# Attention messages of a graph kernel: two operations of nine tiles a block in place of six of three

**Trace summary.** How to read it: one execution, slowest core, us unless ns; L and a number is a source line. 1 busy time by engine, 2 the same in 40 slices (tenths; PEclk the granted TensorE clock), 3 DMA queues, 4 the chain that set the end, 5 groups by cost and what they waited for, 6 DMA issues and landing times.

```text
span 3735.7 us, 49459 instructions
## 1 busy us (share of the span) xinstructions
PE 2426.7 (65%) x14591; PEld 1740.5 (47%) x14592; DVE 2104.1 (56%) x5733; ACT 729.1 (20%) x1115; POOL 1741.4 (47%) x1837
## 2 busy tenths in 40 slices
PE   5879999999999935555535666662333334545556
PEld 3545666666666534444424444442333233444444
DVE  8985555555555636666646666662233233555555
ACT  5870000000000022332222333320000002222222
POOL 2220000000000057777757777725777776777771
PEclk9989999999999967777767777776666666677778
DMA  2000000000000054444434555532221123444441
GB/s 69 2 1 0 0 0 0 0 0 0 0 0 0 15 173 138 138 137 142 124 113 132 155 155 154 151 87 61 59 58 58 58 62 105 131 131 131 130 124 44
DMA packets 139379, 283.87 MB, mean 76 GB/s; under 512 B 35751, under 2 KB 79123, under 8 KB 139155
## 3 DMA queue, kind: packets, MB, share of 16 engines
q0 software_dynamic: 77760, 204.68, 19.5%
q1 hardware_dynamic: 21947, 52.10, 4.1%
q10 hardware_dynamic: 39520, 25.22, 2.3%
HBM read 255.10 MB, written 27.01 MB: 76 GB/s over the span
## 4 chain that ended last, share of the span: by engine, by line
POOL 29%; DVE 12%; PE 11%; issue 10%; DMA 2%; ACT 1%; ACTq 0%; POOLq 0%; DVEq 0%
POOL t_rows L2163 10%; POOL t_rows L1822 10%; POOL t_rows L2484 9%; PE t_sum_ps L1919 5%; DVE t_onehot L1754 2%; DVE t_rows L1998 2%; PE t_product_ps L1643 1%; PE t_sum_ps L2181 1%; PE t_sum_ps L2535 1%; DVE t_stage L2564 1%; DMA t_rows<-kv_table_b,t_src 1%; DVE t_stage L2559 1%; DMA t_rows<-gat_table,t_src 1%; PE t_small_ps L1889 0%; DVE t_so_far L1973 0%
## 5 line engine op out<-in xcount | busy, mean ns | idle before, releaser
L1038 PE MATMUL hop_ps<-parts,counts 128*128 128x384 bf16 (+1 forms) x6150 | 1003.3, 326 | 2.2 <-DVE parts L1099 2.2
L1822 POOL DMA_INDIRECT t_rows<-gat_table,t_src x880 | 837.4, 952 | 326.8 <-issue 265.0
L1038 PEld LDWEIGHTS hop_ps<-parts,counts 128*128 (+1 forms) x6150 | 603.4, 98 | 402.2 <-issue 10.2
L1919 PE MATMUL t_sum_ps<-t_rows,t_onehot 128*128 128x264 f32 x1760 | 506.0, 457 | 229.0 <-DVE t_rows L1998 228.9
L1919 PEld LDWEIGHTS t_sum_ps<-t_rows,t_onehot 128*128 128x128 f32 x1760 | 400.9, 231 | 317.7 <-issue 213.7
L2163 POOL DMA_INDIRECT t_rows<-rel_table_b,t_rel x440 | 418.3, 951 | 211.3 <-issue 132.3
L2484 POOL DMA_INDIRECT t_rows<-kv_table_b,t_src x440 | 416.0, 945 | 152.7 <-issue 131.6
L1464 POOL IOTA t_node<- 128x1 f32 x1 | 0.1, 131 | 1043.6 <-POOLq L106 1043.6
L2181 PE MATMUL t_sum_ps<-t_rows,t_onehot 128*128 128x128 f32 x880 | 160.4, 367 | 332.0 <-DMA t_rows<-rel_table_b,t_rel 332.0
L2181 PEld LDWEIGHTS t_sum_ps<-t_rows,t_onehot 128*128 128x128 f32 x880 | 156.3, 280 | 340.1 <-issue 340.1
L2514 PE MATMUL t_small_ps<-t_own,t_turned 128*128 128x128 bf16 x1032 | 118.6, 312 | 247.6 <-DVE t_stage L2559 242.0
(11 more groups left out here) (351 smaller groups left out, 2866.2 us busy)
## 6 DMA issues: line engine op xcount, KB each, us to landing
t_dst_wide<-dst_row SPq DMA_DIRECT2D x72, 576.0 KB, 4.3
t_rows<-gat_table,t_src POOLq DMA_INDIRECT x880
rel_table_b<-t_stage ACTq DMA_DIRECT2D x25, 512.0 KB, 3.8
t_rows<-rel_table_b,t_rel POOLq DMA_INDIRECT x440, 2.5
t_rows<-kv_table_b,t_src POOLq DMA_INDIRECT x440, 2.7
gat_table<-t_own ACTq DMA_DIRECT2D x10, 520.0 KB, 8.9
kv_table_b<-t_fresh ACTq DMA_DIRECT2D x5, 512.0 KB, 3.0
out<-x SPq DMA_DIRECT2D x6, 256.0 KB
```

The costliest lines, as they stand in the source:

```text
L1038: last = nc.tensor.matmul(ps[bank][0:m, 0:PARTS * D], counts[:, k, columns], parts[old][:, k, :], start=(k == 0), stop=(k == NB - 1))
L1822: c.nc.gpsimd.indirect_dma_start(t.rows[:, slot(k), 0:FW], None, self.table, bass.IndirectOffsetOnAxis(ap=t.src[:, k:k + 1], axis=0)).then ...
L1919: product = c.nc.tensor.matmul(t.pa[b % 2][:, 0:RW], t.onehot[:, hot_at(k), :], t.rows[:, slot(k), :], start=(n == 0), stop=(n == len(ks) ...
```

**Old kernel.**

- time, median of 3 runs: 3741.32 us (3741.09 to 3742.92)
- time of the profiled execution: 3737.53 us
- span of the profiled execution: 3735.7 us
- TensorE matmuls busy: 2426.7 us (65%)
- VectorE busy: 2104.1 us (56%)
- GpSimd busy: 1741.4 us (47%)
- ScalarE busy: 729.1 us (20%)
- message operations (`messages`), VectorE: 252.7 us in 288 operations
- sums (`add_up`), TensorE: 506.0 us in 1760 matmuls
- mean granted TensorE clock, of full speed: 0.804

**Task.**

```python
h = (x @ W).reshape(n, HEADS, HID)          # HEADS = 4, HID = 64
es = jnp.sum(h * asrc, axis=-1)
ed = jnp.sum(h * adst, axis=-1)
e = jax.nn.leaky_relu(es[src] + ed[dst], NEG_SLOPE)
emax = jax.ops.segment_max(e, dst, num_segments=n)
ex = jnp.exp(e - emax[dst])
den = jax.ops.segment_sum(ex, dst, num_segments=n)
alpha = ex / den[dst]
msg = h[src] * alpha[:, :, None]
out = jax.ops.segment_sum(msg, dst, num_segments=n)
return out.mean(axis=1) + b
```

**Change tried.** The messages of a block are made in operations of nine tiles (2304 elements in each of the 128 partitions) in place of three (768), and TensorE waits for `ready` at tiles 0 and 9 in place of every third. The last block with its eight tiles has one operation in place of three.

```diff
-def triples_of(b):
+def halves_of(b):
 
     n = len(tiles_of(b))
-    return [range(lo, min(lo + 3, n)) for lo in range(0, n, 3)]
-
-
-TRIPLES = [sum(len(triples_of(n)) for n in range(b)) for b in range(NB + 1)]
+    return [range(lo, min(lo + 9, n)) for lo in range(0, n, 9)]
+
+
+HALVES = [sum(len(halves_of(n)) for n in range(b)) for b in range(NB + 1)]
...
             for n in range(lo, hi):
                 k = ks[n]
-                if n % 3 == 0:
-                    pe.wait_ge(self.ready, TRIPLES[b] + n // 3 + 1)
+                if n % 9 == 0:
+                    pe.wait_ge(self.ready, HALVES[b] + n // 9 + 1)
                 product = c.nc.tensor.matmul(t.pa[b % 2][:, 0:RW], t.onehot[:, hot_at(k), :], t.rows[:, slot(k), :], start=(n == 0), stop=(n == len(ks) - 1))
...
         def messages(b):
             dve.wait_ge(self.exped, b + 1)
-            for tiles in triples_of(b):
+            for tiles in halves_of(b):
                 at, m = slot(b * CAP) + tiles[0], len(tiles)
```

**Estimate beforehand.** Layer 2 was taken as bound by its block-by-block chain through VectorE and TensorE, layer 1 by GpSimd. Losses of 18, 4, 1.5 and 2 us made 25 us slower: 3766 us, 3752 to 3777 in 8 of 10 cases.

**Effect.** The edit cost 0.7% of the run time.

With two message operations of nine tiles the kernel took 3768.5 us (3765.8 to 3769.9 in 8 runs), against 3742.1 us (3737.5 to 3746.6 in 8 runs) before: 26.4 us more, a ratio of 1.007 with a 95% interval of 1.0059 to 1.0081.

A forecast was written before the change was run, and what follows sets the result against it.

The forecast's parts named there:

- The size of the operations: VectorE's messages: 145 ns fixed plus 1.04 ns an element; two operations of nine tiles take 4.9 us, saving 0.25 us a block.
- The late start is not won back: TensorE's sum starts 2.6 us after the first message operation instead of 1.0, and ends 1.6 us later.
- Layer 1 hides it but for its end: Layer 1: GpSimd's gathers set the pace and hide the delay, except some 2 us at the tail block and its neighbour.
- A set of four blocks in layer 2 loses 4.6 us: Layer 2's chain: three rounds through the sum lose 1.6 us each, the fourth gains 0.25, about 4.6 us a set.
- the fourth round: Layer 2, the round with the norms: the chain passes through all message operations, so it gains 0.25 us.
- The terms of layer 2: Layer 2's losses: four sets 18 us, the last two or three full blocks 4, tail block and neighbour some 1.5.
- Four sets: Layer 2: four sets of four blocks, about 4.6 us each, lose 18 us.
- the full blocks after them: Layer 2: the last two or three full blocks lose another 4 us.
- the tail of layer 2: Layer 2: the tail block, its eight tiles in one operation, and its neighbour lose some 1.5 us.
- the tails of the two layers: Tail block and its neighbour, where nothing hides the delay: some 1.5 us lost in layer 2 and 2 in layer 1.
- The other side: GpSimd's gathers hide the delay in layer 2 too; 0.25 us saved over 20 to 50 blocks: about 3733 us; faster 0.03.

**Why the prediction was right.**

The forecast was 3766 us (3752 to 3777), slower; the kernel took 3768.5 us, 26.4 us more than before. The mechanism was right. That the total came so close is in part luck, as terms that were too small and one that was too large made up for each other (below).

The main cause of the outcome: TensorE may start a block's sum only when the first message operation has ended, and that now covers nine tiles in place of three, 2.47 us in place of 0.87 in the chain. So each sum starts 1.60 us later (2.69 us after the first message operation begins, against 1.09), and in layer 2 the order of waits passes through the sum block after block. With the six operations of before and only TensorE's wait moved to the third and the sixth the kernel took 3776.3 us, so the wait alone makes the loss; with operations of three, six and nine tiles, TensorE starting after three, it took 3741.2 us against 3741.3, so the long operations cost nothing that shows.

Point by point:

- **The size of the operations.** From two rows a fixed part of 145 ns and 1.04 ns an element were worked out, and a pitch of 2.46 us for nine tiles. The operation took 2544 ns (145 + 2304 x 1.04 gives 2541) and 2.47 us in the chain, and two of them save 0.25 us a block. Right.
- **The late start is not won back.** The forecast had the sum start 2.6 us after the first message operation begins in place of 1.0. In the traces it starts after 2.69 in place of 1.09; the difference of 1.6 us stands. The sum takes 0.54 to 0.63 us a tile, the operations behind the first 0.27, so the sum was never held by them and could not gain by finding them ready. TensorE's idle time ahead of the sums grew by 79.5 us over 50 sums, 1.59 each. Right.
- **Layer 1 hides it but for its end.** The gathers were read as the limit of nearly all of layer 1, and of layer 2 in its first blocks alone. ScalarE's copy of the scores waited for its gather in 20 blocks of 25 in layer 1 and in seven in layer 2 (0 to 5, and 8); the first four blocks of layer 2 lost nothing. With the change in layer 1 alone the kernel took 3743.6 us, 2.3 more than before, an interval that includes no loss at all; the layer took 2.7 us more (3.6 in the trace of the whole change), where 2 was forecast and where a layer without any change differed by 1.5. Right, as far as this scatter lets one tell. The hiding is bounded: with one operation of 18 tiles, a start 4.0 us later, the same layer lost 22.4 us.
- **A set of four blocks in layer 2 loses 4.6 us.** From block 8 to 20 it lost 4.8 (100.1 against 95.3 us). The size was right and one step under it was not: the fourth round, in which VectorE also norms the set before, was to run on through all message operations and gain 0.25 us by their pitch. It gained nothing (27.6 us on average over four such rounds, against 27.5). In it TensorE's transposes wait for two things, the normed rows and the end of the sum. Before, the normed rows came last, 12.5 us or so after the first message operation began, and the sum had ended by then. Now they come 0.25 us earlier, but the sum ends 1.6 us later and comes last wherever it is not short: after a sum of 9.6 or 9.7 us the round took 27.2 or 27.0 us, after one of 10.5 us 27.7, after one of 11.3 us 28.5. With one operation of 18 tiles, a start 4.0 us later, such a round took 30.7 us.
- **The terms of layer 2.** Four sets were put at 18 us and cost 20.3 (from 4.5 to 24.8 behind at blocks 4 and 20); the full blocks after them at 4 and cost 1.5; the tail of layer 2 at 1.5 and cost 2.4. Together 24.2 us from block 4 on, against 23.5. The term of the last full blocks was over-sized. Of its three rounds one holds the norms and lost nothing (27.0 us against 27.3), and in the two others the sums happened to take less than those of before (9.8 us against 10.2, and 10.25 against 11.26), which is the clock and not the start. So the four sets were put 2.3 us too low, the tails of the two layers 0.9 and 1.6, the last full blocks 2.5 too high, and the sum came out close.
- **The other side**, in which GpSimd's gathers hide the delay in layer 2 as well, did not come about. GpSimd ran ahead: in layer 2's block 22 the scores were copied 30.0 us after the last gather of the block was issued, and 37.0 us with the change. The lag behind the gathers grew, and the gathers themselves began to be held by the ring (18.1 us of waits for sums, against 2.4). That follows from the lag and is not the cause of the loss, as with the change ScalarE's copy waited for no gather behind block 5 of layer 2.

The Trainium skill, "VectorE: DVE Perf Modes", section "Rules for kernel authors", advises for chained operations to minimize their count rather than the semaphores. The trace bears out what lies under it, and shows its bound: four operations fewer saved 0.25 us a block (0.06 us each), while the 1.6 us by which the first result came later cost six times as much. "Perfetto Trace Analysis" of the Trainium skill, section "Optimizing Scalar/DVE Operations", puts the overhead of a VectorE operation at about 60 ns on SBUF and about 125 ns on PSUM, and says that larger operations can help where the engine is saturated. The message operations read and write their rows in SBUF and read their weights from PSUM; the 0.06 us a pitch of this case matches the first figure. The condition agrees too: VectorE was busy 56% of the span, and the saving did not show.

**What to carry to other kernels.**

Before operations of a producer are merged, compare two prices: the part of the fixed cost that shows in the pitch (here 0.06 us an operation, not the 145 ns of a single one), and the time by which the consumer's first input comes later (here 1.6 us). Where the consumer is slower per tile than the producer, only the first operation's size sets its start, and it is the one to keep small; the ones behind it may grow, as long as each is through before the consumer has used up those ahead of it (here three, six and nine tiles cost nothing). Whether the late start costs anything is read stage by stage: the same change cost 3.6 us in the layer whose blocks wait for their gathers and 23.9 us in the one whose chain runs through the sum. A delay that is hidden, or a round that the chain passes by, stays so only up to a size: 1.6 us a block was hidden in layer 1 and 4.0 was not.

**What the runs showed of the hardware.**

The same sum of 18 tiles took anything from 9.6 to 11.3 us, by where in it TensorE's granted clock rose. Stretches of two sums after the change, with PE's granted clock as a share of full speed, the DMA share and GB/s; the first sum began at 2342.36 us and took 10.53 us, the second at 2443.12 us and took 9.66. A row has the stretch, its length, PE busy and its matmuls, then the other three:

```profile
2336.00:2342.00 6.00, 0.00 (x0) 0.56 0.42 114
...
2344.00:2345.00 1.00, 1.00 (x4) 0.50 0.90 339
2345.00:2346.00 1.00, 1.00 (x3) 0.50 0.95 320
2346.00:2347.00 1.00, 1.00 (x4) 0.51 0.69 246
2347.00:2348.00 1.00, 1.00 (x6) 1.00 0.50 133
...
2437.00:2443.00 6.00, 0.00 (x0) 0.68 0.39 105
2443.00:2444.00 1.00, 0.88 (x2) 0.50 0.33 100
2444.00:2445.00 1.00, 1.00 (x3) 0.50 0.59 143
2445.00:2446.00 1.00, 1.00 (x4) 0.51 0.81 193
2446.00:2447.00 1.00, 1.00 (x6) 1.00 0.78 246
2447.00:2453.00 6.00, 5.99 (x28) 1.00 0.39 108
```

TensorE did no matmul in the six microseconds ahead of either sum, and in that time the clock fell to its lower level (0.50, that is 1.2 GHz). It rose to the upper (2.4 GHz) 4.6 us into the one sum and 2.9 us into the other. At the lower level one matmul of a sum began 0.44 us after the one before (median), at the upper 0.22. So the 1.7 us by which the clock rose later cost half as much, which is the 0.87 us between the two sums. "TensorE: Matmul & The Clock Gate" of the Trainium skill, section "Part 1: The HAM clock gate", tells of the same two levels and says that the number of slow matmuls at a start varies from run to run. The trace agrees on the levels, and here the number varies from sum to sum within one execution. In this kernel that moves a round by up to 1.6 us, as much as the change itself. So single rounds scatter about the 4.8 us a set, and most of the 8 us by which the kernel with the wait alone came out above the change goes with it.
